# Residual convolutions and linear attention on one core: row order of the last matmuls, loads in two parts, whole-pair transfers, and new places for the steps

## The diff under test

UP, DOWN and the stores walk the rows in the order 0, 3, 1, 2 of the 16-row bands, where they walked 0, 1, 2, 3. After the first two bands (rows 0 to 15 and 48 to 63) chunks 0 and 1 of pair a+3 are loaded, after the other two chunks 2 and 3; all four chunks came after the fourth band before. A load or store moves both images of the pair in one transfer on 128 partitions (two transfers on 64 partitions before). The first two UPs wait for the first half of the RELU, the others for the second. The biases and w2 are loaded on ScalarE's queue. All four tables of places are new; the part shown is the end of `LATE`, the table for six of the pairs.

```diff
 LATE = {
...
-    (FOLD, 1): 29.42, (FOLD, 2): 29.43, (FOLD, 3): 29.79, (UP, 0): 30.48, (UP, 1): 31.88, (DOWN, 0): 33.39,
-    (FINISH, 0): 34.64, (UP, 2): 34.74, (DOWN, 1): 36.44, (FINISH, 1): 37.01, (DOWN, 2): 37.25, (UP, 3): 37.35,
-    (FINISH, 2): 37.9, (FINISH, 3): 38.58, (DOWN, 3): 38.88,
+    (FOLD, 3): 29.59, (UP, 0): 30.46, (RELU, 1): 30.75, (UP, 1): 31.94, (DOWN, 0): 32.25, (FINISH, 0): 32.31,
+    (DOWN, 1): 33.9, (UP, 2): 34.31, (FINISH, 1): 34.36, (DOWN, 2): 36.61, (UP, 3): 37.02, (FINISH, 2): 37.11,
+    (FINISH, 3): 37.68, (DOWN, 3): 37.85,
 }
...
+BANDS = (0, 3, 1, 2)
...
+        def pair_of(images, a):
+
+            return images[2 * a:2 * a + 2].rearrange("i c r w -> (i c) r w")
...
             def load_chunk(a, c):
                 at = CHUNK_ROWS * c
-                for p in range(2):
-                    for r in (at, ROWS - CHUNK_ROWS - at):
-                        sp.dma_start(xs[a % X_RING][CH * p:CH * p + CH, 1 + r:1 + r + CHUNK_ROWS, 1:COLS + 1],
-                                     x[2 * a + p][:, r:r + CHUNK_ROWS, :]).then_inc(x_loaded[a % X_RING][c], 16)
...
+                for r in (at, ROWS - CHUNK_ROWS - at):
+                    sp.dma_start(xs[a % X_RING][:, 1 + r:1 + r + CHUNK_ROWS, 1:COLS + 1],
+                                 pair_of(x, a)[:, r:r + CHUNK_ROWS, :]).then_inc(x_loaded[a % X_RING][c], 16)
...
             for a in range(PAIRS):
-                for k in range(4):
-                    use = 4 * a + k
-                    sp.wait_ge(y_ready, use + 1)
-                    for p in range(2):
-                        sp.dma_start(out[2 * a + p][:, 16 * k:16 * k + 16, :],
-                                     y[use % 2][CH * p:CH * p + CH, :].rearrange("p (j w) -> p j w", w=COLS)
-                                     ).then_inc(stored[use % 2], 16)
-                if a + X_RING < PAIRS:
-
-                    sp.wait_ge(down_added, 4 * a + 4)
-                    for c in range(CHUNKS):
-                        load_chunk(a + X_RING, c)
+                for h in range(HALVES):
+                    for k in (2 * h, 2 * h + 1):
+                        store(a, k)
+                    if a + X_RING < PAIRS:
+
+                        sp.wait_ge(down_added, 4 * a + 2 * h + 2)
+                        for c in (2 * h, 2 * h + 1):
+                            load_chunk(a + X_RING, c)
...
                     if k == 0:
 
                         pe.wait_ge(small_taken, 5 * a + 5)
-                        pe.wait_ge(relu_done, 2 * a + 2)
+                    if k % 2 == 0:
+                        pe.wait_ge(relu_done, 2 * a + 1 + k // 2)
                     ring_free(a, s)
                     for j in range(2):
-                        rows = slice(1 + 16 * k + 8 * j, 9 + 16 * k + 8 * j)
+                        top = 1 + 16 * BANDS[k] + 8 * j
+                        rows = slice(top, top + 8)
```

More of the change, by code:

```diff
@@ L153 @@
     {
[L154 to L159, removed]
@@ L160 @@
-        (RECTIFY, CONV0, 1, 1): 42.23, (RECTIFY, CONV0, 2, 1): 28.1,
-    },
-    {
[L163 to L169, removed]
-    },
@@ L171 @@
-    {
[L172 to L178, removed]
+        (SPREAD, CONV0, 1, 1): 10.82, (SPREAD, CONV0, 2, 1): 20.97, (SPREAD, CONV1, 0, 0): -17.56,
@@ new lines @@
+        (SPREAD, CONV1, 0, 1): -13.74, (SPREAD, CONV1, 1, 0): -16.76, (SPREAD, CONV1, 1, 1): 0.08,
+        (SPREAD, CONV1, 2, 0): 32.65, (SPREAD, CONV1, 2, 1): 34.46,
+        (MERGE, CONV0, 1, 1): 19.86, (MERGE, CONV0, 2, 1): 25.4, (MERGE, CONV1, 0, 0): -7.7,
+        (MERGE, CONV1, 0, 1): 4.12, (MERGE, CONV1, 1, 0): 10.07, (MERGE, CONV1, 1, 1): 10.89,
+        (MERGE, CONV1, 2, 0): 35.34, (MERGE, CONV1, 2, 1): 35.91,
+        (RECTIFY, CONV0, 1, 1): 35.65, (RECTIFY, CONV0, 2, 1): 28.79,
+    },
@@ new lines @@
+    {
+        (SPREAD, CONV0, 1, 1): 24.81, (SPREAD, CONV0, 2, 1): 20.65, (SPREAD, CONV1, 0, 0): 8.16,
+        (SPREAD, CONV1, 0, 1): 10.04, (SPREAD, CONV1, 1, 0): -3.38, (SPREAD, CONV1, 1, 1): -2.33,
+        (SPREAD, CONV1, 2, 0): 30.64, (SPREAD, CONV1, 2, 1): 31.18,
+        (MERGE, CONV0, 1, 1): 35.11, (MERGE, CONV0, 2, 1): 28.51, (MERGE, CONV1, 0, 0): 17.54,
+        (MERGE, CONV1, 0, 1): 18.22, (MERGE, CONV1, 1, 0): 9.4, (MERGE, CONV1, 1, 1): 12.5,
+        (MERGE, CONV1, 2, 0): 38.38, (MERGE, CONV1, 2, 1): 39.26,
+        (RECTIFY, CONV0, 1, 1): 38.28, (RECTIFY, CONV0, 2, 1): 27.49,
+    },
@@ new lines @@
+    {
+        (SPREAD, CONV0, 1, 1): 26.06, (SPREAD, CONV0, 2, 1): 19.16, (SPREAD, CONV1, 0, 0): 8.88,
+        (SPREAD, CONV1, 0, 1): 9.4, (SPREAD, CONV1, 1, 0): -4.33, (SPREAD, CONV1, 1, 1): -1.73,
+        (SPREAD, CONV1, 2, 0): 30.64, (SPREAD, CONV1, 2, 1): 37.8,
+        (MERGE, CONV0, 1, 1): 36.38, (MERGE, CONV0, 2, 1): 24.91, (MERGE, CONV1, 0, 0): 16.1,
+        (MERGE, CONV1, 0, 1): 18.69, (MERGE, CONV1, 1, 0): -1.22, (MERGE, CONV1, 1, 1): 11.99,
+        (MERGE, CONV1, 2, 0): 39.47, (MERGE, CONV1, 2, 1): 42.63,
+        (RECTIFY, CONV0, 1, 1): 34.91, (RECTIFY, CONV0, 2, 1): 32.3,
@@ L183 @@
 LATE = {
[L184 to L188, removed]
@@ L189 @@
-    (NORMALISE, 4): 22.42, (NORMALISE, 5): 23, (RELU, 1): 23.1, (NORMALISE, 6): 24.17, (OUTER, 4): 24.36,
-    (NORMALISE, 7): 24.44, (OUTER, 5): 27.06, (OUTER, 6): 27.47, (OUTER, 7): 27.97, (FOLD, 0): 29.25,
-    (FOLD, 1): 29.42, (FOLD, 2): 29.43, (FOLD, 3): 29.79, (UP, 0): 30.48, (UP, 1): 31.88, (DOWN, 0): 33.39,
-    (FINISH, 0): 34.64, (UP, 2): 34.74, (DOWN, 1): 36.44, (FINISH, 1): 37.01, (DOWN, 2): 37.25, (UP, 3): 37.35,
-    (FINISH, 2): 37.9, (FINISH, 3): 38.58, (DOWN, 3): 38.88,
+    (PIXELS, 0): -0.84, (PROJECT, 0): 1.3, (PROJECT, 1): 2.26, (PIXELS, 1): 2.29, (PROJECT, 2): 3.94,
@@ new lines @@
+    (PROJECT, 3): 4.02, (DEVIATION, 0): 4.4, (INVERT, 0): 5.36, (NORMALISE, 0): 6.2, (NORMALISE, 1): 8.13,
+    (NORMALISE, 2): 8.18, (NORMALISE, 3): 8.75, (PIXELS, 2): 10.9, (PIXELS, 3): 11.22, (PROJECT, 4): 11.38,
+    (OUTER, 0): 11.65, (OUTER, 1): 11.97, (OUTER, 2): 14.28, (PROJECT, 5): 14.66, (OUTER, 3): 15.43,
+    (RELU, 0): 16.69, (PROJECT, 6): 17.91, (PROJECT, 7): 19.29, (INVERT, 1): 21.52, (DEVIATION, 1): 21.84,
+    (NORMALISE, 4): 22.01, (NORMALISE, 5): 22.02, (NORMALISE, 6): 23.01, (NORMALISE, 7): 23.3, (OUTER, 4): 25.16,
@@ L194 @@
+    (OUTER, 5): 27.07, (OUTER, 6): 27.22, (OUTER, 7): 27.55, (FOLD, 0): 28.9, (FOLD, 1): 29.25, (FOLD, 2): 29.34,
+    (FOLD, 3): 29.59, (UP, 0): 30.46, (RELU, 1): 30.75, (UP, 1): 31.94, (DOWN, 0): 32.25, (FINISH, 0): 32.31,
+    (DOWN, 1): 33.9, (UP, 2): 34.31, (FINISH, 1): 34.36, (DOWN, 2): 36.61, (UP, 3): 37.02, (FINISH, 2): 37.11,
+    (FINISH, 3): 37.68, (DOWN, 3): 37.85,
 }
 LAST = {
-    (PIXELS, 0): 4.5, (PIXELS, 1): 6.47, (PROJECT, 0): 9.31, (PROJECT, 1): 11.02, (PROJECT, 2): 12.42,
-    (PROJECT, 3): 15.21, (DEVIATION, 0): 16.87, (PIXELS, 2): 17.32, (PIXELS, 3): 18.38, (INVERT, 0): 21.19,
@@ L200 @@
[L200 to L204, removed]
@@ L205 @@
-    (FOLD, 1): 37.84, (FOLD, 2): 37.86, (FOLD, 3): 37.94, (UP, 0): 37.99, (UP, 1): 38.23, (FINISH, 0): 38.34,
-    (FINISH, 1): 38.79, (DOWN, 0): 38.85, (DOWN, 1): 38.9, (UP, 2): 39.61, (DOWN, 2): 39.65, (UP, 3): 40.19,
-    (FINISH, 2): 41.68, (FINISH, 3): 41.9, (DOWN, 3): 41.9,
+    (PIXELS, 0): -0.48, (PIXELS, 1): -0.38, (PROJECT, 0): 9.54, (PROJECT, 1): 11.73, (PROJECT, 2): 12.45,
+    (PIXELS, 2): 13.02, (PROJECT, 3): 14.43, (INVERT, 0): 15.69, (DEVIATION, 0): 17.11, (NORMALISE, 0): 17.26,
@@ new lines @@
+    (PROJECT, 4): 18.56, (NORMALISE, 1): 19.86, (NORMALISE, 2): 19.91, (OUTER, 0): 20.35, (NORMALISE, 3): 21.23,
+    (PROJECT, 5): 23.6, (OUTER, 1): 23.73, (PIXELS, 3): 23.82, (OUTER, 2): 25.09, (PROJECT, 6): 25.69,
+    (PROJECT, 7): 26.25, (OUTER, 3): 26.47, (OUTER, 4): 26.52, (DEVIATION, 1): 26.78, (INVERT, 1): 27.11,
+    (NORMALISE, 4): 28.2, (NORMALISE, 5): 28.23, (OUTER, 5): 28.54, (NORMALISE, 6): 29.8, (NORMALISE, 7): 30.52,
+    (RELU, 0): 30.86, (OUTER, 6): 33.07, (OUTER, 7): 33.76, (FOLD, 0): 34.16, (FOLD, 1): 35.12, (FOLD, 2): 36.84,
@@ L208 @@
+    (FOLD, 3): 36.85, (UP, 0): 37.47, (RELU, 1): 38.4, (DOWN, 0): 38.53, (UP, 1): 39.2, (FINISH, 0): 39.53,
+    (UP, 2): 40.28, (FINISH, 1): 41.23, (DOWN, 1): 41.28, (DOWN, 2): 41.61, (FINISH, 2): 41.9, (UP, 3): 41.9,
+    (FINISH, 3): 41.9, (DOWN, 3): 41.9,
 }
 FINAL = {
-    (PIXELS, 0): 44.12, (PROJECT, 0): 46.6, (PIXELS, 1): 47.22, (PROJECT, 1): 47.51, (PROJECT, 2): 48.31,
-    (PROJECT, 3): 52, (OUTER, 0): 52.69, (DEVIATION, 0): 54.2, (PIXELS, 2): 54.39, (OUTER, 1): 56.6,
-    (INVERT, 0): 57.52, (PIXELS, 3): 58.12, (NORMALISE, 0): 58.7, (NORMALISE, 1): 62.79, (NORMALISE, 2): 64.13,
@@ L215 @@
[L215 to L219, removed]
@@ L220 @@
-    (DOWN, 1): 81.66, (FINISH, 0): 81.99, (FINISH, 1): 82.11, (UP, 3): 82.9, (DOWN, 2): 82.97, (FINISH, 2): 82.99,
-    (FINISH, 3): 83.15, (DOWN, 3): 83.49,
+    (PIXELS, 0): 42.27, (PROJECT, 0): 43.97, (PIXELS, 1): 46.96, (PROJECT, 1): 47.48, (PROJECT, 2): 47.86,
```

(59 more changed lines are left out.)

## The computation

```python
# x: (16, 64, 64, 64)
for _ in range(3):                       # three residual steps
    t = relu(conv3x3(x, w1) + b1)        # "conv0" in the kernel
    x = x + (conv3x3(t, w2) + b2) / 3    # "conv1" in the kernel
x = relu(x)
qkv = einsum('oc,bchw->bhwo', qkv_w, x)  # 8 heads of 8 channels
q, k, v = split(qkv);  k = ln(k);  v = ln(v)
kv = einsum('bhnd,bhne->bhde', k, v) / N         # N = 64*64 pixels
ret = einsum('bhnd,bhde->bhne', q, kv) + x
u = gelu(einsum('oc,bchw->bohw', o1_w, ret))
out = gelu(einsum('oc,bchw->bohw', o2_w, u) + x)
```

## The kernel as it stood

| | |
|---|---|
| median of 3 runs | 1376.8 us (1368.88 to 1379.56) |
| profiled execution | 1380.19 us, its span 1378.2 us |
| TensorE busy | 1207.7 us (88%) |
| VectorE busy | 1085.1 us (79%) |
| ScalarE busy | 598.8 us (43%) |
| mean granted TensorE clock | 0.943 of full speed |
| loads of images | 128 transfers of 128 KB, median 4.8 us from issue to landing |
| stores | 64 transfers of 256 KB, median 3.2 us |
| additions into `xs` | 96 transfers of 528 KB, median 6.2 us |

### Profiler output for the unedited kernel

How to read it: one execution, slowest core, us unless ns; L and a number is a source line. 1 busy time by engine, 2 the same in 40 slices (tenths; PEclk the granted TensorE clock), 3 DMA queues, 4 the chain that set the end, 5 groups by cost and what they waited for, 6 DMA issues and landing times. The chain is left out here.

```text
span 1378.2 us, 40596 instructions
## 1 busy us (share of the span) xinstructions
PE 1207.7 (88%) x18613; PEld 786.5 (57%) x18613; DVE 1085.1 (79%) x1425; ACT 598.8 (43%) x642; POOL 91.5 (7%) x119
## 2 busy tenths in 40 slices
PE   7899999999879996999969999699987999786744
PEld 3557675765547653576536756376564865545442
DVE  4747987899758997599885997769966898978553
ACT  1222324553525534354435535355352553455463
POOL 2000200010000100011010100101000010010000
PEclk9999999999989998999989999899998999998876
DMA  7710601160451507333090411806036150450222
GB/s 119 119 37 2 120 10 33 34 126 4 94 94 34 96 2 140 48 57 73 17 165 8 93 38 48 140 5 125 2 90 97 34 97 1 94 96 2 63 63 62
DMA packets 88666, 88.95 MB, mean 65 GB/s; under 512 B 71856, under 2 KB 71856, under 8 KB 88496
## 3 DMA queue, kind: packets, MB, share of 16 engines
q0 software_dynamic: 13824, 51.91, 20.0%
q1 hardware_dynamic: 74512, 34.16, 13.4%
q10 hardware_dynamic: 160, 0.30, 0.1%
HBM read 17.66 MB, written 16.78 MB: 25 GB/s over the span
## 5 line engine op out<-in xcount | busy, mean ns | idle before, releaser
L949 PE MATMUL ps<-xs,w_t 64*64 64x512 f32 x4608 | 536.7, 613 | 68.8 <-issue 54.6
L949 PEld LDWEIGHTS ps<-xs,w_t 64*64 64x64 f32 x4608 | 243.0, 138 | 319.1 <-issue 282.3
L975 PE MATMUL ps<-v,fw 64*64 64x256 f32 x6912 | 397.9, 379 | 8.5 <-ACT m L546 4.7
L975 PEld LDWEIGHTS ps<-v,fw 64*64 64x64 f32 x6912 | 301.8, 133 | 100.7 <-issue 21.5
L518 ACT ACTIVATE t<-ps,b_col 128x1024 f32<-128x1024 f32 x64 | 72.4, 1131 | 293.2 <-PE ps L949 224.4
L494 POOL DMA_DIRECT2D xs<-dx x96 | 83.5, 972 | 1225.4 <-DVE dx L823 1218.5
L830 DVE TENSOR_REDUCE rstd<-g 128x128 f32<-128x1024 f32 x64 | 76.9, 1215 | 102.2 <-ACT g L600 102.2
L716 DVE TENSOR_TENSOR q<-t 128x2112 f32<-128x2112 f32 x48 | 113.1, 2357 | 33.1 <-ACT t L563 19.7
L982 PE MATMUL ps<-v,sw 64*64 64x256 f32 x2304 | 132.7, 376 | 2.6 <-ACT t L518 2.6
L982 PEld LDWEIGHTS ps<-v,sw 64*64 64x64 f32 x2304 | 106.6, 132 | 29.8 <-issue 8.4
L548 ACT ACTIVATE m<-ps 128x1024 f32<-128x1024 f32 x80 | 81.9, 1024 | 92.5 <-PE ps L975 58.4
(11 more groups left out here) (108 smaller groups left out, 1104.1 us busy)
## 6 DMA issues: line engine op xcount, KB each, us to landing
xs<-dx POOLq DMA_DIRECT2D x96, 528.0 KB, 6.2
xs<-in_x SPq DMA_DIRECT2D x128, 128.0 KB, 4.8
out<-y SPq DMA_DIRECT2D x64, 256.0 KB, 3.2
q<-in_L_conv_w ACTq DMA_DIRECT2D x2, 144.0 KB, 3.5
v<-in_L_conv_w SPq DMA_DIRECT2D x2, 144.0 KB, 2.9
b_col<-in_L_conv_b SPq DMA_DIRECT2D x4, 0.2 KB, 3.7
y<-in_L_conv_qkv_w SPq DMA_DIRECT2D x4, 16.0 KB
y<-in_L_conv_o_w SPq DMA_DIRECT2D x4, 16.0 KB
```

The lines of the kernel that those rows point to most:

```text
L949: last = mm(to[CH * side:CH * side + CH, BANK * p:BANK * p + BANK], w1_t[half, tap, :], tile[half, rows, c:c + COLS], start=tap == 0, stop ...
L975: last = mm(to[CH * i:CH * i + CH, at:at + SPAN], fw[rows, product, c, :], from_t[rows, tiles, place, i, c:c + COLS], start=c == 0, stop=c ...
```

## Expected

TensorE was taken to bound the kernel. From 1376.8 us, five stalls worth 68 us were taken off and 9 us for new waits added, giving 1318 us, range 1300 to 1345.

## Measured

The kernel now needs 5.3% less time.

The changed kernel takes 1303.3 us (median of 4 runs, 1301.86 to 1304.89), the kernel before on the same chips 1373.1 us (1368.88 to 1379.56). The medians differ by 70 us; the ratio is 0.947, with a 95% interval of 0.9443 to 0.9497.

What follows compares the result with a forecast made beforehand.

Steps and rivals of the forecast that it cites:

- The main cause: TensorE's five waits ahead of the first convolution, at loads into a tile in use: 54.6 us idle, 68 us with clock.
- The price of the lower clock: In the 92 matmuls behind a stall: 13.09 us where 10.2 was due, so 2.9 us a stall went to lower clock.
- whole-pair transfers change little, as the bytes and runs stay: At loads and stores: moving a whole pair per transfer changes little, since bytes and 256-byte runs stay; no size given.
- The lead: At the FINISH before chunks 0 and 1 load: new table puts it 2.65 gaps earlier, about 10 us, so block 0 should not wait.
- a first half that would be 3.6 us late: With old places, FINISH at 526.05, 8.5 us issue and 6.6 landing give 542, 3.6 us too late for block 0.
- Taking 9 us back for new waits: Allowance of 9 us for new waits, though VectorE filling about 89% of a period was held bearable.
- The forecast's way to a slower kernel: New places block ScalarE or VectorE on image-tile additions, 6 us for eight pairs; half the stalls stay: 1391 us; slower: 0.04.
- Head and tail as nothing: At the head and the last two pairs, where no load waits: no gain or loss counted.

## Looking back

### Why the prediction was right, and where it was wrong

The forecast was 1318 us, 1300 to 1345, against 1373 to 1377 before; the kernel takes 1303.3 us.

**The main cause was named correctly.** TensorE stood idle ahead of the first convolution at each of the five loads into a tile in use, 54.6 us in all, and its clock was at half speed behind each wait. In the changed kernel that wait is gone. From the first store of pair 0 to that of pair 5, a stretch that holds all five loads, the traced time fell by 75.3 us (819.0 to 743.7): 54.6 us of waits for the loads, 13.8 us of lower clock behind them, 6.6 us of lower clock elsewhere, and 0.3 us of other idle time. What the forecast reckoned with, loads in two parts and new places with one transfer per image, was run as a kernel of its own: it took 1308.9 us and did not wait at these loads.

**The price of the lower clock was right, but the list of its places was not complete.** The forecast took 2.9 us a stall from the 92 matmuls behind one of them, and the five stalls show 2.8 us each (13.8 us). It did not count that the clock also fell, for 1.6 us each, behind four of the five groups of FOLD steps, tiny matmuls that wait for VectorE in turn. The new tables put the first of these steps one gap earlier, and none of the four traces with the new tables shows such a fall, where the four with the old tables have 2 to 5 each. That is 6.6 us more, which no step of the forecast had.

**The step "whole-pair transfers change little, as the bytes and runs stay" was wrong.** Alone, with everything else as before, they brought the kernel to 1334.9 us, 44 us less than before on the same chip. They cut the time from the start of a load to the first convolution from 15.1 to 8.7 us, and the wait for the five loads from 54.6 to 18.2 us. The error did not show in the total, and that is luck: the three parts are not additive. Loads in two parts alone took 1330.7 us, new places alone 1358.1 us; so alone the three save 48, 44 and 16 us, 108 us in sum, where the whole change saves 70. Each works on the same stall, and it can be removed only once.

**The lead was read off the tables, and wrongly.** The forecast counted 2.65 gaps in the table as 10 us of earlier FINISH, to make up for a first half that would be 3.6 us late (its own terms, 526.05 + 8.5 + 6.6 = 541.2 against 538.6, give 2.6 us). Before, FINISH of the second band ended 12.6 us before TensorE ran out of work (538.6 - 526.05); after, 17.6 us before the first convolution (526.81 - 509.26): 5.0 us, half of it. Nor did the first half need it: with the load in two parts on the kernel before and nothing else changed but the order of the bands, block 0 waited at none of the five loads. At the load of pair 4 it started 11.2 us after the first issue, where the forecast reckoned 15.1; eight transfers by themselves were issued in 6.7 us, and not in the 8.5 us of eight out of sixteen in a row. Block 1 waited instead, at four of the five loads, 10.8 us in all. The larger transfers or the new places, either of them, took that wait away.

**Taking 9 us back for new waits was wrong.** Idle time of TensorE apart from the loads was 21.1 us in that stretch before (75.7 - 54.6) and 20.8 us after, though VectorE was busy for 90% of it (668.2 of 743.7 us). The forecast's way to a slower kernel, new places that block ScalarE or VectorE on the additions into the image tile, did not show either. Without the 9 us and with the 6.6 us of clock, the forecast's sum is 1376.8 - 68 - 6.6 = 1302 us, 1 us below the measured time; from the 1373 us that the kernel before took beside the changed one it is 1298 us, 5 us below.

**Head and tail as nothing** holds roughly. The first convolution began at 13.77 instead of 11.08 us, as the first matmuls, which wait for weights, began at 8.6 instead of 5.5 us, but the first store came at 354.4 instead of 355.8 us, and the tail is 1.6 us longer.

### What to carry to other kernels

When several edits aim at one wait, price each against what the others leave of it: here 48, 44 and 16 us alone came to 70 us together, and any two gave 63 to 70. Read a stall at its two ends, when the transfer could start and when its consumer runs dry, and ask of every edit which of the two, or the transfer's own length, it moves; the first load into a reused tile can start with the rows that are free, if the consumer's first block needs only those. Add to the idle time what the clock costs behind it, 2.8 us for each wait of about 11 us here, and look in the clock's own column for falls where nothing long was waited for: three waits of 0.6 us between tiny matmuls cost 1.6 us of clock.

### What was not expected of the hardware

The same 4.19 MB with the same 256-byte runs load in 21.75 us as sixteen transfers over 128 partitions and in 26.63 us as 32 over 64 partitions; the queue's packets take 22% less time in the first form. Partitions and size of a transfer changed together, and no run separates them. At the stalls, where the additions into `xs` run at the same time, the first 1 MB of a load took 8.7 instead of 15.1 us to its first consumer, more than the 18% of the quiet stretch; how much of that is the collision with the additions was not separated. Larger transfers also went with later small ones at the start: the first matmuls, which wait for the weights on ScalarE's queue, began at 7.7 to 8.6 us in the four kernels with whole-pair transfers and at 5.3 to 5.6 us in the four with one transfer per image. And the clock fell behind the FOLD steps although TensorE was never idle for longer than about 0.6 us at a time there: it was busy for 1.35 of the 3 us before.
